# A decoder layer's feed-forward quantisation works on centred x, its last batch gets PSUM banks of its own, and the engines' programs are laid anew

## The edit

The block maxima and the division of x's quantisation take x less its mean (XC) instead of the normalised x; 1/deviation enters only in the scales that the rounded values are multiplied by. XC is formed by ScalarE with the sign turned for batches 0 to 2 and by VectorE for batch 3. The statistics of x2 are read from PSUM. The gate product has a semaphore of its own. Batch 3 uses other PSUM banks in the third stage; its down product starts with the last third of the hidden row, leaves out the identity product with X2, and VectorE adds X2 as it takes the result. The order of the loads, of the gathers and of all five engines' lists is changed, and the first filler group has 11 in place of 13. The diff is cut to its core.

```diff
-        XN3 = each("XN3_", [P, D])
+        XC = each("XC", [P, D])
...
-        gate_ps, xqT_ps = bank[5][:, 0:F], bank[5][:, F:F + S]
-        up_ps = bank[6][:, 0:F]
-        hT_ps, down_ps = bank[7][:, 0:NT * S], bank[7][:, NT * S:NT * S + D]
+        gate_ps, xqT_ps = ([bank[i][:, c] for i in (5, 5, 5, 3)] for c in (slice(0, F), slice(F, F + S)))
+        up_ps = [bank[i][:, 0:F] for i in (6, 6, 6, 1)]
+        hT_ps = [[bank[i][:, c:c + S] for i, c in at] for at in
+                 [((7, 0), (7, S), (7, 2 * S))] * (B - 1) + [((0, 0), (0, S), (1, 0))]]
+        down_ps = [bank[7][:, NT * S:NT * S + D]] * (B - 1) + [bank[6][:, 0:D]]
...
+            load(X[:, 1:2, :], x[:, 1:2, :], x_in[1])
             load(EARLY_SB[:], early, early_in)
-            load(X[:, 1:2, :], x[:, 1:2, :], x_in[1])
+            load(X[:, 2:B, :], x[:, 2:B, :], x_in[2])
+            load(LATE_SB[:], late, late_in)
             load(CTXT[:], ctx, ctx_in)
-            load(LATE_SB[:], late, late_in)
+            load(WF[:], wf, wf_in)
             load(MI[:], mask, mask_in)
-            load(X[:, 2:B, :], x[:, 2:B, :], x_in[2])
-            load(WF[:], wf, wf_in)
             gather_k(0)
             gather_k(3)
             gather_k(5)
             gather_k(1)
             gather_k(4)
+            gather_k(2)
             gather_q(0, 0)
             gather_q(0, 1)
-            gather_k(2)
             gather_q(0, 3)
...
             def divide(q, stage, src):
-                pool.wait_ge(stage, 4)
+                pool.wait_ge(stage, 3)
                 pool.tensor_tensor(blocks(q.norm[:]), blocks(src[:]), spread(q.inv[:], q.n), ALU.mult)\
                     .then_inc(stage, 1)
 
-            def rescale(q, stage, dst, dst_ready):
-                pool.wait_ge(stage, 8)
+            def rescale(q, stage, scaled, dst, dst_ready):
+                pool.wait_ge(stage, 7)
+                pool.wait_ge(scaled, 1)
                 pool.tensor_tensor(blocks(dst[:]), blocks(q.grid[:]), spread(q.minus_scale[:], q.n), ALU.mult)\
                     .then_inc(dst_ready, 1)
...
+            clear_v(0)
+            clear_v(1)
             clear_q()
             power1(0)
             power1(1)
-            clear_v(0)
-            clear_v(1)
             carry_decay()
-            ones_v()
             power1(2)
+            power1(3)
...
-                act.wait_ge(x2_done, b + 1)
+                act.wait_ge(stat3, b + 1)
                 act.activation(X2[b][:], x2_ps, ACT.Identity).then_inc(x2_ready, 1)
+
+            def turned(b):
+
+                act.wait_ge(mv3, b + 1)
+                act.wait_ge(x2_ready, b + 1)
+                act.activation(XC[b][:], X2[b][:], ACT.Identity, bias=MV3[b][:, 0:1], scale=-1.0)\
+                    .then_inc(xc_ready[b], 1)
...
-                act.wait_ge(gu_done, b + 1)
-                act.activation(SG[b][:], gate_ps, ACT.Tanh, scale=0.5).then_inc(sg_ready, 1)
+                act.wait_ge(gate_done, b + 1)
+                act.activation(SG[b][:], gate_ps[b], ACT.Tanh, scale=0.5).then_inc(sg_ready, 1)
...
             first_x()
-            preload()
             decay()
+            minus_identity()
+            identity()
             decay_powers()
-            identity()
             sines()
             carry_sin()
             forward_terms()
-            minus_identity()
+            preload()
             take_bias()
             keys()
-            reload()
             take_x1(0)
             keys_second()
+            keys_third()
...
-                dve.wait_ge(x2_ready, b + 1)
-                dve.bn_stats(ST3[b][:], X2[b][:]).then_inc(stat3, 1)
+                dve.wait_ge(x2_done, b + 1)
+                dve.bn_stats(ST3[b][:], x2_ps).then_inc(stat3, 1)
...
-            def norm3(b):
-                dve.wait_ge(rs3, b + 1)
-                dve.tensor_scalar(XN3[b][:], X2[b][:], MV3[b][:, 0:1], RS3[b][:], ALU.subtract, ALU.mult)\
-                    .then_inc(xn3_ready, 1)
-
-            def quantise(step, q, stage, src, src_ready, b, dst, dst_ready, times=1.0):
-
+            def centred(b):
+
+                dve.wait_ge(mv3, b + 1)
+                dve.wait_ge(x2_ready, b + 1)
+                dve.tensor_scalar(XC[b][:], X2[b][:], MV3[b][:, 0:1], None, ALU.subtract).then_inc(xc_ready[b], 1)
+
+            def quantise(step, q, stage, src, src_ready, scaled, dst, dst_ready, least):
                 if step == 0:
-                    dve.wait_ge(src_ready, b + 1)
+                    dve.wait_ge(*src_ready)
                     dve.tensor_reduce(q.max[:], blocks(src[:]), AX_X, ALU.max, apply_absolute_value=True)\
                         .then_inc(stage, 1)
...
-                    dve.tensor_scalar(q.minus_scale[:], q.max[:], -1.0 / (6.0 * times), -TINY_SCALE,
-                                      ALU.mult, ALU.min).then_inc(stage, 1)
...
             def quantise_x(b, step):
-                quantise(step, q_x[b], x_stage[b], XN3[b], xn3_ready, b, XQ[b], xq_ready[b])
+                quantise(step, q_x[b], x_stage[b], XC[b], (xc_ready[b], 1), x_scaled[b], XQ[b], xq_ready[b],
+                         TINY_SCALE * EPS ** 0.5)
+
+            def scale_x(b):
+
+                dve.wait_ge(x_stage[b], 1)
+                dve.wait_ge(rs3, b + 1)
+                dve.tensor_scalar(q_x[b].minus_scale[:], q_x[b].max[:], RS3[b][:],
+                                  1.0 / 6.0 if b in TURNED else -1.0 / 6.0, ALU.mult, ALU.mult).then_inc(x_scaled[b], 1)
...
             def hidden(b):
 
                 dve.wait_ge(gg_ready, b + 1)
-                dve.tensor_tensor(HH[b][:], GG[b][:], up_ps, ALU.mult).then_inc(hh_ready, 1)
+                dve.wait_ge(gu_done, b + 1)
+                dve.tensor_tensor(HH[b][:], GG[b][:], up_ps[b], ALU.mult).then_inc(hh_ready, 1)
 
             def quantise_h(b, step):
-                quantise(step, q_h[b], h_stage[b], HH[b], hh_ready, b, HQ[b], hq_ready[b], 2.0)
+
+                quantise(step, q_h[b], h_stage[b], HH[b], (hh_ready, b + 1), h_scaled[b], HQ[b], hq_ready[b],
+                         2.0 * TINY_SCALE)
+
+            def scale_h(b):
+                dve.wait_ge(h_stage[b], 1)
+                dve.tensor_scalar(q_h[b].minus_scale[:], q_h[b].max[:], -1.0 / 12.0, -TINY_SCALE, ALU.mult, ALU.min)\
+                    .then_inc(h_scaled[b], 1)
+
+            def take_last_h():
+                dve.wait_ge(hT_done, B)
+                rows = FT[-1][1]
+                dve.tensor_copy(HQT[B - 1][0:rows, NT - 1, :], hT_ps[B - 1][NT - 1][0:rows, :])\
+                    .then_inc(last_hqt_ready, 1)
+
+            def last_out():
+                dve.wait_ge(down_done, B)
+                dve.tensor_tensor(OUT[B - 1][:], down_ps[B - 1], X2[B - 1][:], ALU.add).then_inc(last_out_ready, 1)
...
+            quantise_x(3, 0)
+            quantise_h(1, 0)
+            quantise_x(3, 1)
+            scale_x(3)
+            quantise_x(3, 2)
+            scale_h(1)
+            quantise_x(3, 3)
+            quantise_h(1, 1)
             quantise_h(0, 4)
-            quantise_x(2, 6)
+            quantise_x(3, 4)
+            quantise_h(1, 2)
+            quantise_x(3, 5)
             quantise_h(0, 5)
-            stats3(3)
-            aggregate3(3)
-            eps3(3)
-            quantise_h(1, 0)
-            quantise_h(1, 1)
-            norm3(3)
-            quantise_h(1, 2)
-            quantise_x(3, 0)
-            quantise_x(3, 1)
+            quantise_x(3, 6)
             gated(2)
-            quantise_x(3, 2)
             hidden(2)
-            quantise_x(3, 3)
             quantise_h(2, 0)
-            quantise_x(3, 4)
-            quantise_x(3, 5)
             quantise_h(2, 1)
-            quantise_x(3, 6)
             quantise_h(1, 4)
             quantise_h(2, 2)
             quantise_h(1, 5)
             gated(3)
-            quantise_h(2, 4)
-            quantise_h(2, 5)
             hidden(3)
             quantise_h(3, 0)
             quantise_h(3, 1)
+            scale_h(2)
+            quantise_h(2, 4)
             quantise_h(3, 2)
+            quantise_h(2, 5)
             quantise_h(3, 3)
             quantise_h(3, 4)
+            scale_h(3)
             quantise_h(3, 5)
             quantise_h(3, 6)
+            take_last_h()
+            last_out()
...
             def turn_xq(b):
                 pe.wait_ge(xq_ready[b], 1)
                 if b == 0:
                     pe.wait_ge(wgu_ready, 1)
+                elif b < B - 1:
+                    pe.wait_ge(gg_ready, b)
                 else:
-                    pe.wait_ge(gg_ready, b)
-                pe.transpose(xqT_ps, XQ[b][:], IF).then_inc(xqT_done, 1)
+                    pe.wait_ge(exp_done, NG * B)
+                pe.transpose(xqT_ps[b], XQ[b][:], IF).then_inc(xqT_done, 1)
 
             def gate_up(b):
                 pe.wait_ge(xqt_ready, b + 1)
                 pe.wait_ge(wgu_ready, 2)
-                if b >= 1:
+                if b == B - 1:
```

(127 more changed lines are left out.)

215 lines of the change are left out of this document (105 added, 110 removed).

## The computation

```python
x = x + attn(layernorm(x), ...)            # a decaying complex filter along the sequence, per channel
x = x + xattn(layernorm(x), ctx, ctx, mask, Wq, bq, Wk, bk, Wv, bv, Wo, bo)   # 16 heads of width 8
x = x + ffn(layernorm(x), w_gate, w_up, w_down)

def fp4_quant_dequant(x):                  # blocks of 16 along the last dim
    xb = x.reshape(shape[:-1] + (shape[-1] // BLOCK, BLOCK))
    scale = jnp.max(jnp.abs(xb), axis=-1, keepdims=True) / 6.0
    scale = jnp.maximum(scale, jnp.float32(1e-12))
    xn = xb / scale
    idx = jnp.searchsorted(_MID, jnp.abs(xn))
    q = _GRID[idx] * jnp.sign(xn) * scale
    return q.reshape(shape)

def ffn(x, w_gate, w_up, w_down):          # 128 -> 352 -> 128
    gate, y = fp4_linear(x, w_gate), fp4_linear(x, w_up)
    return fp4_linear(jax.nn.silu(gate) * y, w_down)
```

## The kernel as it stood

| what | value |
|---|---|
| time, median of 2 runs | 83.55 us (83.16 to 83.94) |
| the profiled execution's own time | 82.58 us |
| its span on the slowest core | 80.8 us (cores 79.4 to 80.8) |
| TensorE busy | 71.7 us, 89% |
| VectorE busy | 54.7 us, 68% |
| ScalarE busy | 39.7 us, 49% |
| GpSimd busy | 33.0 us, 41% |
| chain that ended last, by engine | PE 59%, DVE 21%, DMA 8%, ACT 3%, POOL 2% |
| fillers (L1157) | 80, 23.1 us busy |

### One profiled run, no edit

How to read it: one execution, slowest core, us unless ns; L and a number is a source line. 1 busy time by engine, 2 the same in 40 slices (tenths; PEclk the granted TensorE clock), 3 DMA queues, 4 the chain that set the end, 5 groups by cost and what they waited for, 6 DMA issues and landing times.

```text
span 80.8 us, 1752 instructions; the slowest of 8 cores (79.4 to 80.8 us)
## 1 busy us (share of the span) xinstructions
PE 71.7 (89%) x619; PEld 39.9 (49%) x619; DVE 54.7 (68%) x180; ACT 39.7 (49%) x108; POOL 33.0 (41%) x53
## 2 busy tenths in 40 slices
PE   3993399999869698999999999999999999999980
PEld 1322049647434253556645685475535563556550
DVE  3497974979636945575682956657999998296600
ACT  4389049395303446585346397774262323435130
POOL 7505870669260078449879502002112612530000
DMA  1989402625221013200000000000000001001101
GB/s 9 179 270 317 133 0 65 184 82 137 47 49 33 0 31 103 65 8 0 0 0 8 4 0 0 0 0 8 0 0 0 0 4 32 0 8 32 32 0 32
DMA packets 4969, 3.78 MB, mean 47 GB/s; under 512 B 1856, under 2 KB 4416, under 8 KB 4960
## 3 DMA queue, kind: packets, MB, share of 16 engines
q1 hardware_dynamic: 4752, 3.54, 16.8%
q0 software_dynamic: 64, 0.07, 0.3%
q10 hardware_dynamic: 144, 0.07, 0.3%
HBM read 1.83 MB, written 0.26 MB: 26 GB/s over the span
## 4 chain that ended last, share of the span: by engine, by line
PE 59%; DVE 21%; DMA 8%; ACT 3%; POOL 2%; issue 2%; SPq 1%
PE bank L1157 9%; PE bank L1245 5%; PE bank L1267 5%; PE bank L1283 5%; DMA EARLY_SB<-early 4%; DMA QS<-QPARTS 4%; PE bank L1298 4%; PE bank L1249 3%; PE bank L1271 3%; PE bank L1191 3%; PE bank L1367 3%; DVE XN L831 2%; DVE q_x_nudged L931 2%; PE bank L1365 2%; DVE HH L967 2%
## 5 line engine op out<-in xcount | busy, mean ns | idle before, releaser
L1157 PE MATMUL bank<-filler 128*128 128x512 bf16 x80 | 23.1, 404 | 1.9 <-POOL filler L321 1.4
L326 POOL TENSOR_TENSOR RS<-VE,neg_half 128x1 f32<-128x1 f32 x12 | 7.2, 598 | 19.4 <-DVE VE L797 19.4
L881 DVE TENSOR_REDUCE NM<-bank 128x4 f32<-128x512 f32 x16 | 10.3, 685 | 4.3 <-PE bank L1249 4.3
L1157 PEld LDWEIGHTS bank<-filler 128*128 128x128 bf16 x80 | 8.1, 106 | 9.3 <-issue 4.0
L579 ACT ACTIVATE PT<-bank 128x512 f32<-128x512 f32 x16 | 8.9, 595 | 3.8 <-PE bank L1283 3.6
L1245 PE MATMUL bank<-MB,IB 128*128 128x512 bf16 x16 | 5.0, 382 | 1.4 <-DMA QS<-QPARTS 1.1
L399 POOL TENSOR_TENSOR q_h_norm<-HH,q_h_inv 128x352 f32<-128x352 f32 x3 | 2.5, 836 | 6.2 <-DVE q_h_inv L937 6.2
L1298 PE MATMUL bank<-PT,VZ 128*32 128x128 f32 x128 | 5.0, 277 | 0.0
L1283 PE MATMUL bank<-MT,SEL 32*128 32x128 bf16 x64 | 4.9, 215 | 0.0
L1267 PE MATMUL bank<-IB,MB 128*128 128x512 bf16 x16 | 4.8, 382 | 0.0
L404 POOL TENSOR_TENSOR HQ<-q_h_norm,q_h_minus_scale 128x352 f32<-128x352 f32 x3 | 2.4, 784 | 5.1 <-DVE q_h_norm L949 5.1
(11 more groups left out here) (157 smaller groups left out, 165.9 us busy)
## 6 DMA issues: line engine op xcount, KB each, us to landing
KS<-KPARTS SPq DMA_DIRECT2D x6, 128.0 KB, 2.3
WF<-wf SPq DMA_DIRECT2D x1, 560.0 KB, 6.7
QS<-QPARTS SPq DMA_DIRECT2D x6, 64.0 KB, 1.9
LATE_SB<-late SPq DMA_DIRECT2D x1, 329.5 KB, 4.5
QS<-QPARTS SPq DMA_DIRECT2D x10, 32.0 KB, 2.0
CTXT<-ctx_t SPq DMA_DIRECT2D x1, 256.0 KB, 4.0
MI<-mask SPq DMA_DIRECT2D x1, 256.0 KB, 5.4
y<-OUT SPq DMA_DIRECT2D x4, 64.0 KB, 1.6
```

The costliest lines, as they stand in the source:

```text
L326: pool.tensor_tensor(rs[b][:], ve[b][:], neg_half[:], ALU.pow).then_inc(rs_done, 1)
L881: dve.tensor_reduce(NM[b][:, 2 * G * r + e:2 * G * (r + 1):2], bank[e][:].rearrange("p (j k) -> p j k", j=G), AX_X, ALU.max).then_inc(max_ ...
L1157: pe.matmul(spare[:], filler[:, 0:P], filler[:], start=True, stop=True)
```

## Forecast, written ahead of the run

The prediction took one long dependence chain that changes engines to set the end. From 83.55 us it subtracted 1.1 for the front and 2.6 for the end, giving 79.85; it predicted 79.8 us, range 77.6 to 82.2.

## On the chip

The edit saved 7.1% of the run time.

The kernel after takes 77.43 us (median of 11 runs, 76.39 to 79.82); the kernel before, run beside it, 83.74 us (median of 10, 82.49 to 84.23). The ratio is 0.929, with a 95% interval of 0.923 to 0.936: faster by 7%. Some executions are slower at a lower granted clock on some cores; ratios and their intervals leave these out, the medians and ranges in us do not. The span of the slowest core fell from 80.8 to 75.3 us, and TensorE's granted clock stayed at its upper level, 1.00, on both cores shown.

The account below looks back on a forecast made before the run.

Parts of the forecast that it names:

- the front: Start of the kernel: clearing VZ ahead of the chain, parameters queued second and earlier gathers together bring it 1.1 us earlier.
- the tanh behind the gate product alone: Last batch: the tanh starts without waiting for the up product (0.76 us in the records), saving 0.6 us.
- The clearing of VZ: Start: GpSimd's clearing, put ahead of the chain, no longer lies beside a normalisation of 1.54 us, saving about 1.1 us.
- queueing the parameters second: Start: the parameter load queued second gives back some 0.3 us of the gain.
- The gathers' term: Start: third key parts taken earlier let the gathers land earlier, perhaps 0.3 us.
- The middle: TensorE nearly full, VectorE busy 8.24 of 10 us from 60 to 70 us; moved work pays only in part.
- The end: Last batch: its shortened waits come to 3.3 us, counted as 2.6 because VectorE's crowded queue takes part back.
- reading the statistics from PSUM: Last batch: statistics read from PSUM skip a copy of 0.28 us.
- the power off the path: Last batch: the power and its handoffs leave the path to the block maxima, about 0.8 us from variance to normalisation.
- the last hidden product: Last batch: this product no longer waits behind another batch's quantisation, saving 0.9 us.
- the last down product: Last batch: it drops two identity matmuls (0.49 us) and overlaps one copy, saving 0.7 us.
- The strongest counter-case: Memsets in front stretch the angle chain about 1 us; interleaved quantisations and six fillers delay the last batch 2 us: 83.2 us.

## Review

### Why the prediction was right in its direction and short in its size

**The main cause.** Of the 6.14 us by which the median core's last result comes earlier, about 2 come from the front, earned ahead of the first scores: with the new front alone the last result came 2.2 us earlier and the kernel took 80.25 us. The other four come from quantising x less its mean, from other PSUM banks and an own end for the last batch, and from the tanh behind the gate product alone, all under the new order, which by itself earns nothing behind the first scores. What they would earn under the old order was not run. With the new order but without the first two (and with the tanh behind both products) the kernel took 81.55 us and its last result came at 76.45 us, against 77.43 and 72.12 us with them. (Some 0.8 us of that 81.55 lie outside the cores' spans; the last section comes back to them.) Of the 4.3 us between the last results, putting the normalised x back cost 1.4, putting the last batch back into the shared banks, with its old end, cost 2.6, and the rest was not measured by itself.

**The total.** 79.8 us was forecast, with a range of 77.6 to 82.2, and 77.43 measured (ratio 0.929, interval 0.923 to 0.936). Faster was right; the median lies just below the range. 3.7 us were summed up, 6.3 came. Three parts of the sum were off, not all to the same side.

**The front: forecast 1.1 us, measured 2.6 up to the first scores.** The clearing of VZ was taken at 1.1 us from a normalisation of 1.54 us beside it. That term holds: moved back alone, the clearing stretched that operation to 1.53 us and delayed the first scores by 1.1 us. The rows had told it: 0.34 us without the clearing, and an end 0.08 us behind the clearing's (9.91 against 7.99 + 1.84) with it. The Trainium skill, in "SBUF — State Buffer", section "SBUF: two separate sides", says that VectorE and GpSimd share a port pair as an exclusive lock, held for a whole instruction, and that the other "fully blocks". The trace agrees; it agrees too in that in the run with the clearing moved back an operation with two SBUF inputs took its normal 0.34 us beside it (the sum for the carry, 0.12 us behind the clearing's start), for the page has such an operation contend only with a GpSimd one that reads SBUF. The 0.3 us forecast as lost by queueing the parameters second were not lost: VectorE's first use of them began at 3.99 us, before at 4.09. The gathers' term, 0.3 us, was near: putting only the third key parts and their gather back cost this stretch 0.4 us. The step that failed is that nothing else was counted between the key product and the first scores. That stretch shrank by 1.6 us (12.57 to 11.00); the other 1.2 belong to its new lists and were not taken apart.

**The middle: forecast nothing, measured 2.0 us.** The prediction went from the first scores straight to the last batch, saying that TensorE is nearly full in the middle. From the first scores to the last exponentials it is (30.36 of 31.50 us, 1.86 of them fillers), but from there to the last x2 product 2.39 of its 6.45 busy us are fillers. From the first scores to the last exponentials the median core took 0.6 us less, and from there to the last x2 product 1.4 us less (6.59 to 5.20). With the front alone neither moved. In the second stretch the last attention row's normalisation starts at 54.14 us, 3.0 us behind the last exponentials, where it was 4.7 us behind them (59.21): on VectorE eight operations of other batches' quantisations stood between the reciprocal it needs and itself (57.26 to 59.21), and now it follows at once (53.85 to 54.14):

```profile
57.26 0.25 DVE L901 RECIPROCAL RZ<-bank 128x16 f32<-128x16 f32 x1
...
59.21 0.24 DVE L907 TENSOR_TENSOR ON<-bank,RZ 128x128 f32<-128x128 f32 x1
```

```profile
53.85 0.25 DVE L923 RECIPROCAL RZ<-bank 128x16 f32<-128x16 f32 x1
...
54.14 0.29 DVE L929 TENSOR_TENSOR ON<-bank,RZ 128x128 f32<-128x128 f32 x1
```

That was visible in the list, and was not priced. The list is not the whole of it: with the new order without the other parts the two stretches together were only 0.25 us shorter than before. Putting the normalised x back took 0.9 of the 2.0 us away; the other 0.8 went only with the shared banks and the tanh's wait for both products in one kernel, and as the shared banks alone took nothing there, it is most likely the tanh's.

**The end: forecast 2.6 us, measured 1.6 up to the last result** (17.73 to 16.14 us from the last x2 product), and the terms show why. Right or better: reading the statistics from PSUM (forecast 0.28; from product to statistics 0.87 us before, 0.03 after), the power off the path (0.8; from the mean and variance to the block maxima 1.44 before, 0.47 after), the tanh behind the gate product alone (0.6; from the quantised x to the tanh 2.24 before, 1.65 after). Putting the normalised x back, though, cost the last batch's own chain only 0.4 us and 0.9 us in earlier stretches, where VectorE's list made TensorE wait 0.6 to 0.8 us for the first quantised x.

Wrong: the last hidden product, forecast 0.9 us. From the tanh to it the slowest cores took 1.93 us before and 1.57 after, but from it to the quantised hidden row 4.46 before and 5.00 after. Batch 2's two operations (0.52 and 0.46 us) had only changed sides: in both lists VectorE does them before it finishes the last row. Wrong also: the last down product, forecast 0.7 us. It and the copies are shorter, but from the quantised hidden row to the result taken it takes 0.42 us more (2.72 to 3.14), since its turn waits 0.8 us behind five fillers and its product behind batch 2's. The own banks and the own end earned their 2 us or so by avoiding a wait that the new order would have made, and which the old kernel did not have.

**The range** was too high by what the middle gave. The strongest counter-case, 83.2 us by memsets beside the angle chain, did not come: the clearing in front lies beside VectorE's own clearing of KS, which takes 1.76 us with it as before. Its second half, a last batch held up by interleaved quantisations and fillers, came in small: the 0.5 and 0.8 us just told.

### What to carry to other kernels

Moving an operation down an in-order list removes a wait only if it does not delay something just as urgent there: find what the moved work now stands in front of, down to the last result, before counting its gain. An order that brings two batches closer together needs buffers for two; price order and buffers together. Here the order alone behind the scores earned nothing; the banks alone, which were not run, would have found no wait to remove, since in the kernel before the last turn started 0.05 us behind its row (76.15 and 76.10 us). When work before a full stretch starts earlier, count the whole gain: here 2.2 of 2.3 us arrived at the end.

### What the runs showed of the hardware that had not been expected

The last stores of the kernel after took longer. Their issues, four on the slowest core, and their time to landing, before and after:

```profile
L279 SPq DMA_DIRECT2D y<-OUT x4: 332/338/353, 66.6 to 78.8; - x4
...
DMA to landing us min/median/max: 1.6/1.6/1.6
```

```profile
L289 SPq DMA_DIRECT2D y<-OUT x4: 332/354/1258, 65.7 to 72.5; - x4
...
DMA to landing us min/median/max: 1.5/2.0/2.6
```

One issue took 1.26 us in place of 0.34, and the slowest landing 2.6 us in place of 1.6; seven of the eight cores show an issue of 0.7 us or more (0.73 to 1.26). It looks as if the last two stores, 0.7 us apart where they had been 3.3 apart, got in each other's way. They did not: with the normalised x put back they are as close, and on all eight cores the last issue took 0.33 us and the landing 1.5 to 1.6. What goes with the delay is a transfer of another queue, the one that the page calls instruction (q8, 16 KB each). In the kernel after, the last of these starts at 71.1 to 71.9 us on the seven slow cores, 0.03 to 0.16 us behind the issue of batch 2's store, and takes 0.96 to 1.41 us; the two cores where it takes longest have the slowest landings. On the eighth core it starts at 76.2 us, behind the end, and both stores landed in 1.6 us. With the normalised x put back, on every core that shows it, it starts at 76.9 us or later, behind the end as well. So where this transfer falls among the stores, the span behind the last result is 2.5 us in place of 2.0.

Where it falls behind the end, it seems to cost too, and more. In the two kernels where it does so on every core that shows it (normalised x back, and the new order alone), 2.5 to 2.9 us of each run's time lie outside the slowest core's span; in every run of before and after, where on most cores it falls within, 1.7 to 2.0. No run moved this transfer alone, so that it is the cause is argued from the rows. Either way some tenths of a microsecond of a small change's effect can be the place of such a transfer and not the change.

VectorE's last rescaling of x took 0.87 us beside GpSimd's division of a hidden row (59.79 to 60.93 in the timeline above), where the same operation took 0.29 us for batch 0, and ended 0.14 us behind it: here an operation with two SBUF inputs waited for a GpSimd operation that reads SBUF. GpSimd's division itself took 1.14 us, where it took 0.79 for batch 0; a VectorE operation of 0.51 us had begun 0.02 us ahead of it (59.77).
